# One queue for the weight loads, scores of a pair in one block, output products eight slots behind, and a tail of its own

### What does this kernel compute?

```python
h = jnp.maximum(_layernorm(x, axis=-1), 0.0)        # x: (128, 128, 384)
q, k, v = (heads(h @ W + b) for W, b in ((Wq, bq), (Wk, bk), (Wv, bv)))
scores = jnp.einsum('bhqd,bhkd->bhqk', q, k) / 8.0
probs = jax.nn.softmax(scores + jnp.where(adj, 0.0, NEG)[:, None], axis=-1)
ctx = jnp.einsum('bhqk,bhkd->bhqd', probs, v)
return x + merge(ctx) @ Wf + bf
```

### What does the change do?

The four weights are loaded on SyncE's queue in the order Wq, Wv, Wf, Wk (before, Wv there and Wq, Wf, Wk on ScalarE's), the two biases first on ScalarE's. The start of each engine is written out: the first graphs are normalised ahead of the splits of the weights. On TensorE, the scores of graphs g and g+1 are one block in the even slot, after the three chunks; on VectorE the order of an even and an odd slot differs. The output product is eight slots behind (ring of six for c_turned). The loop ends two slots before the last graph's, and each engine has its own list for the rest; the last context's split is on ScalarE and VectorE and the last store is two.

```diff
-OUT_BEHIND = 4
-STORE_BEHIND = 6
+OUT_BEHIND = 8
+STORE_BEHIND = 10
+C_RING = 6
...
 # SyncE
-            load_x(0, 0)
+            load_x(0)
+            load_w(0, Wq)
             load_w(2, Wv)
-            load_x(1, 1)
-            for n in range(2):
-                load_adj(n, n)
+            load_w(3, Wf)
+            load_x(1)
+            load_w(1, Wk)
+            load_adj(0)
+            load_adj(1)
...
 # VectorE
+                chunk(k, 0)
                 if has(m):
+                    moments_out(m)
+                if g % 2 == 0:
+                    if has(g - SPLIT_BEHIND):
+                        low_half(g - SPLIT_BEHIND)
+                    chunk(k, 1)
+                    chunk(k, 2)
+                    if has(g):
+                        mask_scores(g)
+                        row_max(g)
+                else:
+                    if has(g):
+                        mask_scores(g)
+                    chunk(k, 1)
+                    if has(g):
+                        row_max(g)
+                    chunk(k, 2)
+                    if has(g - SPLIT_BEHIND):
+                        low_half(g - SPLIT_BEHIND)
+                v_low(k)
+                if has(g - OUT_BEHIND):
+                    add_residual(g - OUT_BEHIND)
+                if has(g - MIX_BEHIND):
+                    normalise(g - MIX_BEHIND)
...
 # ScalarE
+            def slot(g):
                 k = g + PROJ_AHEAD
+                if has(g + NORM_AHEAD):
+                    normalise_x(g + NORM_AHEAD)
+                if has(g - SPLIT_BEHIND):
+                    high_half(g - SPLIT_BEHIND)
+                for c in range(C):
+                    chunk(k, c)
+                v_high(k)
                 if has(g):
+                    exponentials(g)
...
 # TensorE
+            def score(g):
+                cur, half = (g // 2) % 2, g % 2
+                if half == 0:
+                    done(pe, s_chunk_lo[2], g + 1)
+                done(pe, s_p_lo, g - 2)
...
+            def slot(g):
                 k = g + PROJ_AHEAD
                 y = g - OUT_BEHIND
+                if k % 2 == 0:
+                    landed(pe, s_h_turned[k % 4], k // 4)
+                    landed(pe, s_h_turned[(k + 1) % 4], k // 4)
+                done(pe, s_chunk_lo[2], k - 1)
+                chunk(k, 0)
+                done(pe, s_v_lo, k - 1)
+                chunk(k, 1)
+                if has(y - 1):
+                    done(pe, s_out, y - 1)
+                else:
+                    done(pe, s_chunk_lo[1], k - 1)
+                if k == 0:
+                    sum_peak(1)
+                chunk(k, 2)
+                if has(g) and g % 2 == 0:
+                    score(g)
+                    score(g + 1)
+                done(pe, s_chunk_lo[0], k)
+                values(k)
...
                 if has(y):
+                    done(pe, s_chunk_lo[1], k)
+                    project_out(y)
+                if has(g - MIX_BEHIND):
+                    mix_values(g - MIX_BEHIND)
...
+            score(B - 2)
+            done(pe, s_chunk_lo[2], B - 1)
+            project_out(LATE)
+            mix_values(B - 4)
+            score(B - 1)
+            done(pe, s_v_lo, B - 1)
+            project_out(LATE + 1)
+            done(pe, s_out, LATE - 1)
+            project_out(LATE + 2)
+            mix_values(B - 3)
+            for y in range(LATE + 3, LATE + 5):
+                done(pe, s_out, y - 3)
+                project_out(y)
+            mix_values(B - 2)
+            done(pe, s_out, LATE + 2)
+            project_out(LATE + 5)
+            mix_values(B - 1)
+            for y in range(LATE + 6, B):
+                done(pe, s_out, y - 3)
+                project_out(y)
```

More of the change, by code:

```diff
@@ L173, in gnn_kernel @@
         s_c_lo = sem("s_c_lo")
-        s_c_turned = [sem(f"s_c_turned{i}") for i in range(2)]
+        s_last_c_hi = sem("s_last_c_hi")
+        s_last_c_lo = sem("s_last_c_lo")
+        s_c_turned = [sem(f"s_c_turned{i}") for i in range(C_RING)]
         s_y = sem("s_y")
@@ L196, in gnn_kernel @@
         EARLY = 4
[L197 to L210, removed]
+        LAST = B - 1 - PROJ_AHEAD
+        LATE = LAST - OUT_BEHIND + 1
         V_USE, OUT_USE = 3, 4
@@ L285, in _, with load_adj, turn_h @@
-            run_slots(slot, FIRST)
-            for parity in range(2):
-                sp.wait_ge(s_store[parity], 16 * (B // 4))
+            def load_adj(n):
+                sp.dma_start(adj_in[:, n % 2, :, :], adj_pair[n]).then_inc(s_adj[n % 2], 16)
+            def turn_h(j):
+                parity, a = (j // 2) % 2, j % 2
+                done(sp, s_h_lo, j)
+                done(sp, s_v, j - 3 - a)
+                sp.dma_start_transpose(
+                    h_turned[:, parity, :, :, a * S:(a + 1) * S].rearrange("p l c t -> p (l c) t"),
+                    h_half[:, j % 4, :, :].rearrange("p l n -> p (l n)")).then_inc(s_h_turned[j % 4], 16)
@@ new lines, in _ @@
+            load_adj(1)
+            def slot(g):
+                n = g // 2
+                even = g % 2 == 0
+                if has(g + HT_AHEAD):
+                    turn_h(g + HT_AHEAD)
+                if even and has(g - STORE_BEHIND):
+                    store(n - STORE_BEHIND // 2)
+                if even and has(g) and has(g + 4):
+                    done(sp, s_mask, g + 1)
+                    load_adj(n + 2)
+                if has(g - TURN_BEHIND):
+                    turn_c(g - TURN_BEHIND)
+                if even and has(g + 4) and has(g + 8):
+                    last = g + NORM_AHEAD
+                    done(sp, s_h, last)
+                    if last < EARLY:
+                        done(sp, s_kept, last)
+                    else:
+                        resid_ready(sp, last)
+                    load_x(n + 4)
+                if has(g - SPLIT_BEHIND):
+                    turn_p(g - SPLIT_BEHIND)
@@ new lines, in _ @@
+            for g in range(FIRST, LAST + 1):
+                slot(g)
+            store((LATE - 1) // 2)
+            turn_c(B - 5)
+            turn_p(B - 3)
+            turn_p(B - 2)
+            turn_c(B - 4)
+            turn_p(B - 1)
+            store((LATE + 1) // 2)
+            turn_c(B - 3)
+            store((LATE + 3) // 2)
+            store((LATE + 5) // 2)
+            turn_c(B - 2)
+            turn_c(B - 1)
+            store((LATE + 7) // 2)
+            store_one(B - 2)
+            store_one(B - 1)
@@ new lines, in add_first_bias @@
+            def add_first_bias(m):
+                done(pool, s_kept, m)
+                nc.gpsimd.tensor_tensor(resid[:, m * H:(m + 1) * H], resid[:, m * H:(m + 1) * H], out_bias[:, :],
+                                        ALU.add).then_inc(s_first_resid, 1)
+            def slot(g):
+                if has(g - TURN_BEHIND):
+                    split_context(g - TURN_BEHIND)
+                if has(g + NORM_AHEAD):
+                    split_h(g + NORM_AHEAD)
+                if has(g + STATS_AHEAD):
+                    norm_factors(g + STATS_AHEAD)
+                if has(g + MASK_AHEAD):
+                    widen_mask(g + MASK_AHEAD)
+                if has(g + STATS_AHEAD):
+                    add_bias(g + STATS_AHEAD)
+                if 0 <= g < EARLY:
+                    add_first_bias(g)
@@ L351, in _ @@
+            norm_factors(0)
+            norm_factors(1)
+            split_h(0)
+            split_h(1)
+            norm_factors(2)
+            split_h(2)
+            norm_factors(3)
+            for g in range(FIRST + EARLY, LAST + 1):
+                slot(g)
+            for t in range(B - 5, B - 1):
+                split_context(t)
         @block.scalar
         def _(act):
-            def load_w(i, w):
-                act.dma_start(w_raw[:, i, :, :], w.rearrange("(c p) n -> p c n", p=P)).then_inc(s_weights[i], 16)
@@ L418, in keep, with normalise_x @@
-            def keep(m):
-                act.wait_ge(s_x[m // 2], 16)
-                nc.scalar.activation(resid[:, m * H:(m + 1) * H], x_in[:, m // 2, m % 2, :], ACT.Copy).then_inc(s_kept, 1)
-            first_slots(slot, FIRST, FIRST + 3)
+            def normalise_x(j):
+                i = j % 4
+                done(act, s_shift, j)
+                done(act, s_h_lo, j - 4)
+                nc.scalar.activation(h_rows[:, i, :], x_in[:, (j // 2) % 2, j % 2, :], ACT.Relu, bias=shift[:, i:i + 1],
+                                     scale=rstd[:, i:i + 1]).then_inc(s_h, 1)
@@ new lines, in chunk, with v_high @@
+            def chunk(k, c):
+                a = k % 2
+                done(act, s_chunk[c], k)
+                if k < 2:
+                    act.wait_ge(s_b_up, k + 1)
+                nc.scalar.activation(qk_hi[:, (k // 2) % 2, a, c, :], chunk_bank(k, c)[:, 0:PAIR], ACT.Identity,
+                                     bias=b_up[:, a, c:c + 1]).then_inc(s_chunk_hi[c], 1)
+            def v_high(k):
+                done(act, s_v, k)
+                if k == 0:
```

(215 more changed lines are left out.)

424 lines of the change are left out of this document (109 added, 315 removed).

### Where does the old version spend its time?

One profiled execution on the slowest core, in us unless ns is written; L12 is line 12 of the kernel. 1 busy time (PEld: TensorE's weight loads), 2 busy tenths in 40 slices (PEclk: granted clock), 3 DMA queues, 4 the chain that ended last, 5 costly groups with the idle time before them and its releaser, 6 DMA issues.

```text
span 963.2 us, 27886 instructions
## 1 busy us (share of the span) xinstructions
PE 927.0 (96%) x10382; PEld 691.6 (72%) x10382; DVE 840.3 (87%) x1820; ACT 628.4 (65%) x1546; POOL 644.4 (67%) x1033
## 2 busy tenths in 40 slices
PE   3789999999999999999999999999999999999986
PEld 2567777777777777777777777777777777777763
DVE  4789989899899898998998989989989899899882
ACT  3676766766667667666676676666766767667661
POOL 3777677676676776767767767677677676776621
PEclk9999999999999999999999999999999999999997
DMA  6378898898899999889889889889898988898865
GB/s 176 66 134 169 165 178 170 162 187 166 160 178 164 169 171 176 159 167 184 168 159 175 171 166 178 174 154 182 159 178 165 176 161 170 182 168 161 147 124 125
DMA packets 460358, 157.48 MB, mean 163 GB/s; under 512 B 425872, under 2 KB 460176, under 8 KB 460224
## 3 DMA queue, kind: packets, MB, share of 16 engines
q1 hardware_dynamic: 458128, 153.74, 84.5%
q10 hardware_dynamic: 2000, 1.77, 0.6%
q0 software_dynamic: 96, 0.20, 0.1%
HBM read 29.82 MB, written 25.17 MB: 57 GB/s over the span
## 4 chain that ended last, share of the span: by engine, by line
PE 92%; DVE 3%; DMA 2%; ACT 1%; POOL 1%; issue 0%; SPq 0%; ACTq 0%; POOLq 0%; DVEq 0%
PE ps_proj L219 77%; PE ps_scores L621 8%; PE ps_ctx L668 2%; PE ps_ctx L670 2%; PE ps_ctx L672 2%; DMA b_raw<-in_L_gnn_bk_dram 1%; DMA c_turned<-c_half 1%; DVE w_lo L438 1%; DMA p_turned<-p_half 0%; ACT w_hi L365 0%; ACT ps_scores L412 0%; DVE masked L515 0%; DVE neg_max L521 0%; DVE context L558 0%; DVE qk_lo L478 0%
## 5 line engine op out<-in xcount | busy, mean ns | idle before, releaser
L219 PE MATMUL ps_proj<-h_turned,w_hi 128*128 128x256 f16 x2304 | 392.6, 273 | 2.9 <-DVE qk_lo L478 2.4
L219 PE MATMUL ps_proj<-h_turned,w_lo 128*128 128x256 f16 x1152 | 314.1, 273 | 0.0
L377 ACT ACTIVATE qk_hi<-ps_proj,b_up 128x256 f16<-128x256 f32 x384 | 179.5, 469 | 163.5 <-PE ps_proj L219 163.5
L478 DVE SCALAR_TENSOR_TENSOR qk_lo<-ps_proj,b_up,qk_hi 128x256 f16<-128x256 f32 x384 | 183.5, 478 | 63.0 <-ACT qk_hi L377 63.0
L412 ACT ACTIVATE ps_scores<-masked,neg_max 128x128 f32<-128x128 f32 x768 | 232.3, 358 | 3.3 <-DVE neg_max L521 3.0
L219 PEld LDWEIGHTS ps_proj<-h_turned,w_hi 128*128 128x128 f16 x2304 | 206.4, 98 | 38.0 <-issue 3.8
L305 POOL CAST c_half<-context 128x384 f16<-128x384 f32 x128 | 65.7, 513 | 236.2 <-DVE context L558 236.2
L219 PE MATMUL ps_proj<-w_hi,c_turned 128*128 128x384 f16 x768 | 190.5, 331 | 7.6 <-DMA c_turned<-c_half 7.6
L219 PE MATMUL ps_proj<-w_hi,h_turned 128*128 128x384 f16 x768 | 188.1, 327 | 5.0 <-DVE w_lo L438 2.9
L405 ACT ACTIVATE v_hi<-ps_proj 128x384 f16<-128x384 f32 x128 | 63.3, 494 | 128.4 <-PE ps_proj L219 128.4
L342 POOL TENSOR_TENSOR resid<-x_in,out_bias 128x384 f32<-128x384 f32 x124 | 123.6, 997 | 9.9
(11 more groups left out here) (60 smaller groups left out, 1618.0 us busy)
## 6 DMA issues: line engine op xcount, KB each, us to landing
x_in<-in_x_dram SPq DMA_DIRECT2D x64, 384.0 KB, 3.8
out_dram<-y_out SPq DMA_DIRECT2D x64, 384.0 KB, 2.8
adj_in<-in_adj_dram SPq DMA_DIRECT2D x64, 32.0 KB, 2.5
h_turned<-h_half SPq DMA_TRANSPOSE x128, 3.8
p_turned<-p_half SPq DMA_TRANSPOSE x128, 4.6
c_turned<-c_half SPq DMA_TRANSPOSE x128, 2.7
w_raw<-in_L_gnn_Wq_dram ACTq DMA_DIRECT2D x1, 576.0 KB, 5.4
w_raw<-in_L_gnn_Wv_dram SPq DMA_DIRECT2D x1, 576.0 KB, 8.0
```

The costliest lines, as they stand in the source:

```text
L219: last = nc.tensor.matmul(o, w, m, start=start and i == 0, stop=stop and i == len(pairs) - 1)
L377: nc.scalar.activation(qk_hi[:, parity, a, c, :], proj_bank(g, c)[:, 0:PAIR], ACT.Identity, bias=b_up[:, a, c:c + 1]).then_inc(s_chunk_hi[ ...
L478: nc.vector.scalar_tensor_tensor(qk_lo[:, parity, a, c, :], proj_bank(g, c)[:, 0:PAIR], b_up[:, a, c:c + 1], qk_hi[:, parity, a, c, :], AL ...
```

### How fast was the old version?

| what | value |
|---|---|
| median of three runs | 963.48 us |
| the profiled execution | 965.03 us, its span 963.2 us |
| TensorE busy | 927.0 us (96%) |
| VectorE busy | 840.3 us (87%) |
| GpSimd busy | 644.4 us (67%) |
| ScalarE busy | 628.4 us (65%) |
| TensorE busy, 0 to 30 us | 11.43 us |
| TensorE busy, 100 to 900 us | 800.00 us |
| TensorE busy, 930 to 964 us | 20.53 us |

### What happened to the run time?

Run time went down by 0.7%.

The changed kernel takes 956.83 us (median of six, 954.29 to 959.43) against 963.38 us of the kernel before (962.47 to 964.86): ratio 0.993, 95% interval 0.9918 to 0.9942. That is 6.6 us faster. The forecast was 943.5 us (931 to 957), 20 us faster, three times what came. The profiled execution of after took 954.29 us, the fastest of its six, with a span of 952.5 us. That of before took 965.03 us, more than any of its six timed ones.

The account below looks back on a forecast made before the run. The prediction took TensorE as busy throughout between 100 and 900 us, a slot every 7.13 us; 963.5 - 6 (block) - 3 (start) - 7 (tail chain) - 4 (held-back products) = 943.5 us, range 931 to 957.

Parts of the forecast that it names:

- The 11 us forecast from the tail and from holding back output products: End: 7 us from one chain whose waits held-back products fill, 4 us from four more products leaving full slots.
- at most 12 us for the block: Steady stretch, TensorE: one score block for two graphs saves about 0.19 us of switches, 62 times; half counted, 6 us.
- a ring that the block closes: Steady stretch: second score waits for previous odd graph's low half; 5.7 us plus TensorE's 8.5, together 14.2 for two slots.
- the way to the other side that the prediction named: Steady stretch: VectorE late with the low half, ring 14.7 us for two slots, 976 us; chance of slower 0.08.
- The start was forecast at 3 us: Start: bias load took 10.38 us behind Wq, shorter if issued first; weights still need loads and VectorE work; 3 us gained.
- 4 us to them: Full slots: four more output products of 1.5 us leave them for the tail's waits; 4 us gained.
- the 2 us that it took off for the filling slots: Start: filling slots give back about 2 us of what four more held-back products save; 4 us remain.
- 24 us for one chain from the last scores: Tail: softmax, transpose, mix, split, transpose, product, store as one chain, held-back products filling the waits; 7 us gained.
- the 31 us: Tail of the kernel before: time passing after the last full slot, whose 36 matmuls end at 931.8.

### Why the forecast of 20 us became 6.6

**The main cause.** Most of what the change brought is the pair block of scores. With the block alone put into the kernel before, it took 957.9 us against 963.5, 5.6 us less; with the block taken out of the changed kernel again, that took 960.4 us against 956.8, 3.6 us more. The block makes two slots of the steady stretch 0.11 us shorter (14.26 to 14.15 us), 5.8 us between graph 20 and graph 124. The 11 us forecast from the tail and from holding back output products are what failed. The tail was forecast by setting two stretches against each other that begin at different places, and holding back more products changed nothing: with the products four slots behind in place of eight the changed kernel took 956.0 us against 956.8.

**Right, and for the reason given: the steady stretch.** The prediction took at most 12 us for the block, since two of four switches between projections and scores fall away, and halved it for a ring that the block closes, a chain of waits that comes back to where it began and so sets the shortest time of a round: 14.2 us for two slots, against 14.06 if TensorE were free. The measured 14.15 us is that ring. The second score of a block waits for the low half of the previous odd graph. In 60 of the 62 blocks between 40 and 915 us it starts 0.057 or 0.058 us after the end of that low half; in the kernel before, a score starts about 2.05 us after it. The parts agree too: 8.69 us on TensorE from the second score to the values of the odd slot (8.5 in the prediction), 5.45 us on ScalarE and VectorE (5.7). The wait takes 0.09 us of every two slots, and 14.15 less 0.09 is the 14.06 us of a free TensorE. In the last two blocks of the loop the low half was early, by 0.09 and 0.52 us, and the gap in the middle was gone. This is the last one, VectorE and TensorE:

```profile
912.47 0.95 DVE L584 TENSOR_TENSOR p_half<-ps_scores,p_half 128x768 f16<-128x768 f32 x1
...
913.88 0.22 PE L753 MATMUL ps_scores<-qk_lo,qk_hi 64*128 64x128 f16 x2
913.93 0.22 PE L753 MATMUL ps_scores<-qk_hi 64*128 64x128 f16 x2
```

So a wait that is already met costs nothing visible here; the 0.09 us are the time that the low half comes late.

On the two losses that remain at the edges no run here decides. The Trainium skill, "TensorEngine Tiling (Array Packing)", section "Key Properties", says that a change of the tiling mode drains TensorE. The trace agrees as far as it goes: the scores use 64 rows and the projections 128, and 0.09 us stay at the exit of every block, with the wait between the scores and without it. Waits stand at both edges as well, but for work done long before, and between two scores such a wait cost nothing.

When the wait for the low half was moved ahead of the whole block, the ring grew by the first score, two slots took 14.65 us and the kernel 987.6 us. That is the way to the other side that the prediction named, a ring of 14.7 us and 976 us, and the changed kernel is one wait away from it.

**Overlooked: a second ring, at the start.** The start was forecast at 3 us. TensorE begins 3.3 us sooner, but at graph 20 only 1.5 us are left. In the slots that have no output product the prediction let TensorE gain. But the block also closes a ring that passes through the exponentials of both graphs and only 2.3 us of TensorE. It takes 14.11 us, so these slots take 7.05 us, not much less than the full ones. From graph 2 to graph 20 the changed kernel needs 128.6 us and the block alone in the kernel before 128.8, where the kernel before needs 127.1 and the changed kernel with its scores apart 127.2: the ring costs 1.4 to 1.7 us. For the same reason the four products more held back leave nothing shorter at the start. The prediction had given 4 us to them, after the 2 us that it took off for the filling slots.

**Wrong: the tail.** The prediction added up 24 us for one chain from the last scores (softmax, transpose, mix, split, transpose, product, store) and set it against 31 us before, which gave 7. The chain itself came out: from the start of the last scores to the end the changed kernel needs 24.2 us. But the 31 us begin at the end of the last full slot, and the last scores begin 4.2 us after that, before (931.8 to 936.0) as in the changed kernel (924.1 to 928.3). These are the last scores of before, then of after, from the timeline of TensorE.

```profile
935.99 0.23 PE L621 MATMUL ps_scores<-qk_hi 64*128 64x128 f16 x2 [0.47 <-DVE p_half L533]
...
928.25 0.23 PE L753 MATMUL ps_scores<-qk_hi 64*128 64x128 f16 x2
```

Like against like, the chain from the last scores fell from 27.2 to 24.2 us, and the stretch after the last full slot from 31.4 to 28.4: 3.0 us, not 7. The step that failed is that comparison; it put the 4.2 us at nothing. That 24 us were hit is in part luck, for the chain had no output buffers in it. VectorE's list puts the residual of a held-back product ahead of the normalisation of graph 126; with two pairs of output buffers that addition waited 4.4 us for a store to land, with normalisation, the last mix and all behind it. This is the timeline of after, VectorE, at that place.

```profile
935.27 1.13 DVE L594 SCALAR_TENSOR_TENSOR y_out<-ps_proj,consts,resid 128x384 f32<-128x384 f32 x2
940.82 0.62 DVE L594 SCALAR_TENSOR_TENSOR y_out<-ps_proj,consts,resid 128x384 f32<-128x384 f32 x1 [4.41 <-DMA out_dram<-y_out]
941.35 0.18 DVE L599 RECIPROCAL inv_sum<-ps_ctx 128x6 f32<-128x6 f32 x1
```

With four pairs of buffers and nothing else changed the kernel took 952.7 us, 4.1 us less; in the profiles, both at full clock in the tail, the last stretch fell by 1.3 us only. With the products four slots behind, the list of waits of the tail has no such wait. So the products held back did not fill the waits of the tail, they made one.

**The clock in the tail, and what stays open.** Part of the tail is TensorE's granted clock. The windows of before (us, TensorE busy, weight loads, VectorE, ScalarE, GpSimd, granted clock) show half clock, the 1.2 GHz level, for most of 950 to 960 us, after TensorE had been idle a third of the 20 us ahead of it. (The changed kernel's TensorE was idle for 5.5 of the same 20 us and kept full clock.)

```profile
930.00:940.00 10.00, 6.72 (x96) 4.39 (x94) 9.46 (x15) 6.55 (x19) 2.83 (x4) 0.95 0.82 133
940.00:950.00 10.00, 6.74 (x62) 3.84 (x59) 3.65 (x8) 1.74 (x5) 2.83 (x4) 0.84 0.77 169
950.00:960.00 10.00, 7.07 (x36) 3.37 (x36) 2.06 (x5) 0.00 (x0) 1.42 (x2) 0.53 0.26 73
```

Nine matmuls of an output product took 3.04 to 3.06 us at that clock and take 1.5 us at full clock. The changed kernel's profiled execution had full clock from 40 us to the last moment (mean 0.998), but four of the other five of its executions had a mean of 0.996 and one 0.995, and took 955.8 to 959.4 us. The Trainium skill, "TensorE: Matmul & The Clock Gate", section "What's actually happening", has the same two levels, with the lower one granted after idleness; the windows above agree. With four pairs of output buffers the four executions had 0.998 to 1.000 and stayed between 952.4 and 953.8 us. That fits, but the profiles of the other five executions were not taken, so how much of the 4.1 us is the wait itself and how much the clock is not shown. Between the two profiles the whole span differs by 1.9 us, of which 0.6 had come by graph 20, where the buffers play no part. What the new orders of the tail are worth without the clock's part also stays open: the chain of before from the last scores on, 27.2 us, ran partly at half clock, and the block alone, with the old tail, needed 35.7 us for the last stretch, the changed kernel 34.5 in its best execution. If start and steady stretch were in every execution what they are in the profiles, they alone would give 7.0 us (1.5, 5.8 and -0.3), so of the 6.6 us between the medians next to nothing would be the tail's. That is an estimate from one profile of each kernel.

### What carries over to other kernels?

When work is taken out of slots on the busiest engine, look for the shortest way round through the other engines before counting a gain. Here one ring, of 14.11 us, held the start of the pipeline by itself, and another, of 14.15 us, set the steady stretch, 0.09 us above the 14.06 of TensorE alone. The second showed in no list of waits and in no share of busy time. It showed in the lag from the end of what an instruction waits for to its start: the same 0.057 us in block after block is a wait, 2 us are none. One wait moved ahead of 18 short matmuls then made the kernel 31 us slower.

When a new chain is set against an old one, let both begin at the same event: 4.2 of the 7 us forecast from the tail were the way between two starting points. And draw the chain with the in-order lists and the buffer rings in it, the output buffers too: one addition that waited for a store kept the last mix back, and two pairs of buffers more gave 4.1 us in the medians, against 6.6 for the whole change.

### What did the runs show of the hardware?

- A score matmul on TensorE starts 0.057 or 0.058 us after the end of the VectorE instruction that it waits for (60 of 62 blocks of the changed kernel). Where that instruction had ended 0.09 us before or earlier, the matmul followed the pair ahead of it after the usual 0.05 us: a wait already met cost nothing visible.
- Between matmuls of 128 rows and a block of matmuls of 64 rows about 0.09 us are lost on the way in and again on the way out, beyond the usual 0.11 and 0.055 us.
- SyncE takes 1.2 to 1.6 us to issue one transpose in the tail, at times 2.4 us, and nothing behind it in its queue starts meanwhile.
